# Second edge layer: where the column total of the squares stands on TensorE; first spreading stage: the scale product on VectorE in two buffers

## The diff under test

In the second edge layer the two totals, which stood together ahead of the products, are parted: the total of the values stays, the total of the squares now follows the last four look-ups of the round. In the first spreading stage the product with `AB` moves from GpSimd to VectorE, where it follows the scans of a round, and has two buffers (`XG[0]` and `XG[1]`) in place of one.

```diff
-                def totals(i, k):
-                    last = isinstance(i, int) and i == NPAIR - 1
+                def row_total(i):
                     pe.wait_ge(sem("l1 elu"), i + 1)
-                    total(PS[4], HH[:, bass.ds(i * 512, 512)], False, last)
+                    total(PS[4], HH[:, bass.ds(i * 512, 512)], False, isinstance(i, int) and i == NPAIR - 1)
+
+                def square_total(i, k):
                     pe.wait_ge(sem("l1 squared"), i + 1)
-                    total(PS[5], H2[k], False, last).then_inc(sem("l1 summed"), 1)
+                    total(PS[5], H2[k], False, isinstance(i, int) and i == NPAIR - 1).then_inc(sem("l1 summed"), 1)
...
                     if began(i - 1):
-                        totals(i - 1, 1 - k)
+                        row_total(i - 1)
                     pe.wait_ge(sem("l1 scanned"), 4 * i + 4)
                     for j in range(4):
                         ins = nc.tensor.matmul(PS[1][:, j * P:(j + 1) * P], S[:, j * P:(j + 1) * P], bd["w1"][:], start=True, stop=True)
                     ins.then_inc(sem("l1 products"), 1)
                     if exists(i + 3):
                         look(i + 3, 1 - k, range(4, 8))
+                    if began(i - 1):
+                        square_total(i - 1, 1 - k)
...
-                    def offset(i):
+                    def offset(i, k):
                         down = i * -1 + (NPAIR - 1)
                         xd = rows(XD[:, bass.ds(down * 512, 512)])
-                        nc.gpsimd.tensor_tensor(ZT[:], rows(HH[:, bass.ds(down * 512, 512)]), bcd(AB[:]), ALU.mult).then_inc(sem(name + " ah"), 1)
                         pool.wait_ge(sem(name + " ah"), i + 1)
                         pool.sem_inc(sem(name + " pool turn"), 1)
-                        nc.gpsimd.tensor_tensor(xd, xd, ZT[:], ALU.add).then_inc(sem(name + " z"), 1)
-                        pool.wait_ge(sem(name + " z"), i + 1)
+                        nc.gpsimd.tensor_tensor(xd, xd, ZT[k][:], ALU.add).then_inc(sem(name + " z"), 1)
...
                 def _(dve):
+                    def scaled(i, k):
+                        down = i * -1 + (NPAIR - 1)
+                        if not (isinstance(i, int) and i < 2):
+                            dve.wait_ge(sem(name + " z"), i - 1)
+                        nc.vector.tensor_tensor(ZT[k][:], rows(HH[:, bass.ds(down * 512, 512)]), bcd(AB[:]), ALU.mult).then_inc(sem(name + " ah"), 1)
...
+                    if make_z:
+                        for i in range(5):
+                            scaled(i, i % 2)
...
                             dve.wait_ge(sem(name + " spread"), 4 * i + 2 * u + 2)
+                        if make_z and exists(i + 5):
+                            scaled(i + 5, (j + 1) % 2)
                     quads(dve, body, first=4, peel=4)
-        ZT = XG[0]
+        ZT = XG
         spread("s2", make_z=True)
```

More of the change, by code:

```diff
@@ L1264, in body @@
                         look(i + 3, 1 - k, range(4, 8))
+                    if began(i - 1):
+                        square_total(i - 1, 1 - k)
                 rounds(pe, body, first=2, peel=2)
-                totals(NPAIR - 1, (NPAIR - 1) % 2)
+                row_total(NPAIR - 1)
+                square_total(NPAIR - 1, (NPAIR - 1) % 2)
             @block.vector
@@ L1454, in _ @@
                         for i in range(5):
-                            offset(i)
+                            offset(i, i % 2)
                     mask(0, 0, 0)
@@ L1461, in body @@
                         if make_z and exists(i + 5):
-                            offset(i + 5)
+                            offset(i + 5, (j + 1) % 2)
                     quads(pool, body, first=4, peel=4)
```

## The program it belongs to

```python
h = jnp.maximum(_layernorm(x, axis=-1), 0.0)
x = x + _L1_gnn_ref(h, edge_index, L1_gnn_W, L1_gnn_gamma, L1_gnn_beta)
# in _L1_gnn_ref
mean_agg = segment_sum(x[src], dst) / jnp.maximum(cnt, 1.0)[:, None]
h = jax.nn.elu(mean_agg @ W)
mu = jnp.mean(h, axis=0)
var = jnp.var(h, axis=0)
out = (h - mu) * jax.lax.rsqrt(var + BN_EPS) * gamma + beta
```

## Where the time went without the edit

| what | value |
|---|---|
| time, median of 3 (lowest to highest) | 2692.39 us (2692.17 to 2694.2) |
| the profiled execution: its time, its span | 2693.97 us, 2692.3 us |
| mean granted TensorE clock, share of full speed | 0.846 |
| busy share of the span: PE, DVE, ACT, POOL | 70%, 71%, 37%, 59% |
| second edge layer, 750 to 900 us (11 rounds): PE, DVE, POOL busy; clock | 98.94, 124.17, 84.43 us; 0.75 |
| first spreading stage, 1072 to 1180 us: PE, DVE, POOL busy; clock | 52.73, 70.05, 72.50 us; 0.75 |

### Its profile

The page is one execution under the profiler, slowest core; times in us unless marked ns, Lnnn a source line. Parts: engine busy times, 40 slices in busy tenths (PEclk is TensorE's granted clock), DMA queues, the critical chain, the costliest instruction groups (busy, mean ns, idle before and its releaser), DMA issues. The chain is left out here.

```text
span 2692.3 us, 27094 instructions
## 1 busy us (share of the span) xinstructions
PE 1890.3 (70%) x5928; PEld 934.1 (35%) x5928; DVE 1916.8 (71%) x3542; ACT 985.1 (37%) x1677; POOL 1579.0 (59%) x1463
## 2 busy tenths in 40 slices
PE   2449999997666663434655224658888699999895
PEld 1324444443444431211222112224444244444342
DVE  6947787775888874654555575967887588887773
ACT  0000000000111123434454003747677476776563
POOL 3756666774655535657776122337775257777775
PEclk9969999998777776766777556969999799999997
DMA  2124444443222212321111243313332445555441
GB/s 71 30 71 117 134 121 126 137 114 95 47 47 48 48 25 103 117 79 25 25 25 22 77 137 112 117 49 95 86 94 74 117 129 152 144 148 139 125 133 43
DMA packets 154298, 242.29 MB, mean 90 GB/s; under 512 B 45017, under 2 KB 72900, under 8 KB 153381
## 3 DMA queue, kind: packets, MB, share of 16 engines
q1 hardware_dynamic: 111870, 203.58, 24.7%
q0 software_dynamic: 38400, 37.35, 8.0%
q10 hardware_dynamic: 3958, 0.63, 0.1%
HBM read 183.38 MB, written 66.71 MB: 93 GB/s over the span
## 5 line engine op out<-in xcount | busy, mean ns | idle before, releaser
L1148 POOL DMA_INDIRECT G<-ta,ST x400 | 391.6, 979 | 221.1 <-issue 114.6
L1033 PE MATMUL ps<-big,W0S 128*128 128x512 f32 x800 | 354.6, 597 | 7.5 <-DVE big L1073 7.5
L2241 POOL DMA_INDIRECT out_dram<-XG,SCT x200 | 246.3, 1232 | 103.8 <-issue 103.5
L890 ACT ACTIVATE SQ<-XC 128x512 f32<-128x512 f32 x100 | 63.0, 630 | 537.0 <-DVE XC L885 537.0
L970 POOL DMA_INDIRECT G<-in_x_dram,ST x200 | 198.4, 992 | 86.9 <-issue 64.7
L1033 PEld LDWEIGHTS ps<-big,W0S 128*128 128x128 f32 x800 | 149.6, 192 | 178.0 <-issue 170.0
L2234 POOL DMA_INDIRECT XD<-tb,ST x120 | 140.3, 1170 | 90.6 <-ACT ST L1142 54.6
L919 DVE TENSOR_TENSOR_SCAN S<-FL,CR,ps 64x512 f32<-64x512 bf16 x100 | 127.6, 1276 | 92.0 <-PE ps L1056 90.2
L1153 PE MATMUL ps<-ident,H 128*128 128x128 f32 x300 | 59.4, 331 | 187.9 <-DVE H L906 185.0
L72 ACT ACT_TABLE_LOAD x57 | 73.1, 1283 | 320.0 <-PEq L68 316.0
L978 POOL DMA_INDIRECT XG<-in_x_dram,ST x136 | 137.5, 1011 | 78.0 <-issue 46.2
(11 more groups left out here) (454 smaller groups left out, 4914.6 us busy)
## 6 DMA issues: line engine op xcount, KB each, us to landing
ta<-XD SPq DMA_DIRECT2D x50, 256.0 KB
Y<-XD SPq DMA_DIRECT2D x50, 256.0 KB, 2.4
W0S<-ew_d SPq DMA_DIRECT2D x25, 512.0 KB
TY<-rcnt_d SPq DMA_DIRECT2D x25, 512.0 KB
ta<-in_x_dram SPq DMA_DIRECT2D x25, 500.0 KB, 5.6
tb<-in_x_dram SPq DMA_DIRECT2D x25, 500.0 KB, 6.3
G<-in_x_dram SPq DMA_DIRECT2D x50, 224.0 KB
out_dram<-XG SPq DMA_DIRECT2D x50, 224.0 KB
```

Of the source, the lines that this page charges most:

```text
L1033: ins = nc.tensor.matmul(PS[2 + 2 * h + m][:], W0S[:, g, 2 * m:2 * m + 2, :].rearrange("p l o -> p (l o)"), MASKED[h][g], start=(g == 0), ...
L1148: nc.gpsimd.indirect_dma_start(G[k][:, c, :], None, table, bass.IndirectOffsetOnAxis(ap=ST[k][:, 0, c:c + 1], axis=0)).then_inc(sem(f"{nam ...
L2241: nc.gpsimd.indirect_dma_start(out, bass.IndirectOffsetOnAxis(ap=SCT[:, k, c:c + 1], axis=0), ROW[k][:, c, :], None, bounds_check=N - 1, o ...
```

## Forecast, written ahead of the run

VectorE's wait for look-ups was taken to bound the edge layer, a ring of waits the spreading stage. 24 and 16 us, together 40 us, gave 2652 us, 2632 to 2674 us in 8 of 10 cases.

## Timing with the edit

Change in run time: -1.7%.

The kernel takes 2645.73 us (median of four runs, 2642.66 to 2647.73) against 2692.28 us of the kernel before: ratio 0.9828, 95% interval 0.9815 to 0.9841, so 46.6 us or 1.7% faster. The profiled execution after has a span of 2642.8 us; before it was 2692.3 us.

The account below looks back on a forecast made before the run.

Parts of the forecast that it names:

- VectorE sets the round of the edge layer: Second edge layer: VectorE works all the time but for one long wait, 1.53 us, for the fifth look-up.
- Behind the look-ups the total is free: Second edge layer: the total of the squares moves where TensorE idles anyway; products and look-ups come up to 1.6 us earlier.
- 24 us for the edge layer: Second edge layer: 0.8 to 1.5 us in each of 22 rounds, 18 to 33 us; slow clock may return part.
- 16 us for the spreading stage: First spreading stage: about 0.75 us a round, 15 us over some 20 rounds, plus some 2 us of start; 16 us taken.
- a ring of two rounds: Spreading stage: mask, product, sum, copy, turning, deviation span two rounds; the product, 1.26 us and some 0.25 us hand-over, leaves.
- The forecast round of 5.9 us: Spreading stage: a round of 6.7 us loses about 0.75 us; VectorE's own work, about 5.3 us, stays under the new round.
- The product was put at 0.7 us on VectorE: Spreading stage: VectorE takes the product on at about 0.7 us, since its 128x512 multiply takes 0.69.
- The shorter start: Spreading stage: a shorter start gives some 2 us, beside the 15 us from the rounds.
- The way to the other side: Both stages: look-ups wholly at half clock, picks 0.9 us later, slowed product eats spreading gain: 2712 us; slower, chance 0.04.

## Looking back

### Why the prediction was right, and where its terms were off

The main cause of the 46.6 us, first: in the second edge layer VectorE's picks no longer wait for a total that nobody needs at that time. The wait of the fifth pick, 1.53 us in most rounds (29.4 us in the 20 rounds from 700 to 960 us), fell to 0, 0.25 or 0.75 us (4.3 us in the same window), and the stretch up to the end of that layer from 1008.39 to 980.37 us, 28.0 us. That half of the change alone made the kernel 29.8 us faster. The smaller cause: in the spreading stage the product with `AB` left a ring of waits (mask, product, sum, copy, turning, deviation, next mask), and the stage went from 191.0 to 172.1 us, 18.9 us; that half alone made the kernel 18.2 us faster. Each half brought more than the forecast gave it (24 and 16 us).

- **VectorE sets the round of the edge layer, and waits there only for the look-ups.** Right, and shown: with the total put between the products and the look-ups, so that only the products were early, the kernel took 2673.51 us, as slow as with the old edge layer and the new spreading stage (2673.26 us), and the pick waited again (28.8 us in 19 rounds from 700 to 960 us).
- **Behind the look-ups the total is free.** Right, and shown: with the total left out for all groups but the last the kernel took 2646.02 us, with it 2645.73 us.
- **24 us for the edge layer, since earlier products fall into slow clock.** The mechanism was right, the size of the deduction was not. It was to cost up to half of the 1.5 us in the rounds. It does so in one round of five: the products take about 1.86 us and the pick waits about 0.74 us. In another they take 1.38 us and the wait is 0.25 us, and in the other three 1.13 to 1.19 us and there is no wait. Over the 21 rounds from 699 to 945 us the waits add up to 4.3 us, 0.2 a round. The starts of the products show the same: 20 rounds took 272.4 us before (698.90 to 971.34) and take 246.1 us after (699.00 to 945.10). So 1.3 us are gained a round, about 29 us over 22 rounds, where 1.1 us a round were forecast.
- **16 us for the spreading stage by a ring of two rounds.** Right in the mechanism: with the product left on GpSimd, but ahead of the mask where GpSimd waits anyway, the kernel took 2642.51 us although GpSimd was busier than before the change. What counts is that the product left the ring, not which engine does it. That the ring spans two rounds shows in the masks of the kernel before: the one at 1099.61 us and the one two rounds later, at 1113.27 us, are joined by it, 13.66 us. The forecast round of 5.9 us was met, in part by luck: the forecast went from 6.7 us, a count of 15 rounds in 100 us, down by 0.75, while from mask to mask a round took 6.83 us and became 0.93 shorter. Over some 20 rounds these 0.93 us are 18.6 us.
- **Two terms of that ring were mis-sized, and work against each other.** The product was put at 0.7 us on VectorE; it takes 0.99 us in the mean, and GpSimd's sum waits 0.87 us a round for it. The forecast of 16 us had no term for that; only its way to a slower kernel named a product slowed beside GpSimd. On the other side GpSimd's sum of product and `XD` fell from 1.89 to 1.27 us, for which the prediction had no term either: all 20 sums of the steady rounds started during a scan of VectorE before (1.89 to 2.11 us), and none does after (1.26 to 1.27 us). An estimate without the wait for VectorE: the ring loses the product (1.26), a hand-over (0.25) and the 0.62 us of the sum, 2.1 us in two rounds, so a round would take 6.83 - 1.06 = 5.77 us. With the product ahead of the mask on GpSimd, where no such wait arises, a round took 5.67 us; after the change it takes 5.90 us.
- **The shorter start, 2 us.** VectorE's first multiply of the stage came 34.5 us behind the end of the edge layer before (1008.39 to 1042.87) and 33.1 us after (980.37 to 1013.44): 1.4 us.
- **The two buffers** had no term of their own in the forecast. With one buffer the kernel took 2645.46 us: the second brings nothing that can be measured.
- **The way to the other side** asked for look-ups wholly at the half clock, and for a product so much slowed on VectorE beside GpSimd that the gain of the spreading stage is gone. The first did not come: the last look-ups took 1.51 us in two neighbouring rounds of the timeline after, as before the change, at a granted clock of 1.00. The second came in part: the product took 0.99 us in the mean and up to 1.74 us, but the stage still became 18.9 us shorter, and VectorE still waits 7.1 us in 100 for the mask.

What stays open: the last 2.6 us of the 49.5 us between the two profiled spans lie behind the changed stages, and no run tells them from scatter: in the eight profiled executions that part took 1487.6 to 1492.9 us, whatever was changed ahead of it. Why the products meet the slow clock in only two rounds of five is not shown either.

### What to carry to other kernels

On an engine that runs in order, what stands ahead of an operation that another engine waits for costs that engine's time, however small its own share: here 1.77 us of a total made VectorE wait 1.53 us. Look for work in front of it whose result is needed only later, and put it where the engine idles. To see whether moved work is really free, leave it out; here the time stayed (2646.02 us with the total left out, 2645.73 us with it at its new place), so there was nothing more to gain there. In a ring of waits that spans several rounds, count which operations lie in the ring; an operation can leave it by changing its place in the same engine's program, without changing the engine.

### What the runs showed of the hardware

In the spreading stage VectorE and GpSimd held each other up where each read two operands out of SBUF, and the one that started later was the one held up. In the timeline after, two products of two neighbouring rounds, and GpSimd's masks (start, duration, engine, line, operation):

```profile
1051.62 0.69 DVE L1602 TENSOR_TENSOR XG<-HH,AB 128x512 f32<-128x512 f32 x1 [0.18 <-DVE CR L1624]
...
1052.18 1.15 POOL L1454 TENSOR_TENSOR H<-G,big 128x512 f32<-128x512 f32 x1 [3.50 <-ACT G L1526]
...
1057.41 1.16 POOL L1454 TENSOR_TENSOR H<-G,big 128x512 f32<-128x512 f32 x1 [2.84 <-ACT G L1526]
1057.51 1.60 DVE L1602 TENSOR_TENSOR XG<-HH,AB 128x512 f32<-128x512 f32 x1 [0.18 <-DVE CR L1624]
```

Mostly by itself the product takes 0.69 us; started 0.1 us behind the mask it takes 1.60 us. The mask, which was running first, keeps its 1.16 us. GpSimd's sum (L1442 before, L1445 after) shows both sides; first the kernel before, then the kernel after:

```profile
1101.58 1.49 DVE L1612 TENSOR_TENSOR_SCAN big<-big,CR,H 64x512 f32<-64x512 bf16 x1
1102.24 1.89 POOL L1442 TENSOR_TENSOR XD<-XD,XG 128x512 f32 x1 [0.25 <-POOL XG L1439]
```

```profile
1065.44 1.26 POOL L1445 TENSOR_TENSOR XD<-XD,XG 128x512 f32 x1 [0.86 <-DVE XG L1602]
1065.83 1.96 DVE L1622 TENSOR_TENSOR_SCAN big<-big,CR,H 64x512 f32<-64x512 bf16 x1
```
